# Attention's loop of six blocks a lap replaced by all 64 blocks written out on four engines

### What does this kernel compute?

```python
def attention(fmap, w_qkv, rel_height, rel_width):        # HEADS, DH = 4, 128
    qkv = jnp.einsum('oc,bchw->bohw', w_qkv, fmap)
    q, k, v = map(to_heads, jnp.split(qkv, 3, axis=1))    # b, 4, 4096, 128
    q = q * DH ** -0.5
    sim = jnp.einsum('bhid,bhjd->bhij', q, k)
    sim = sim + rel_pos_bias(q, rel_height, rel_width)
    attn = jax.nn.softmax(sim, axis=-1)
    out = jnp.einsum('bhij,bhjd->bhid', attn, v)
    return out.transpose(0, 1, 3, 2).reshape(b, HEADS * DH, H, W)

x = x + attention(_ln_c(x), ...)
t = _to_tokens(x)                                         # 4096 tokens of 512
mem = number of thresholds below the first normed feature of the token
t = t + sum over k of (mem == k) * (_ln_t(t) @ W[k])      # 8 matrices 512 x 512
```

### What was edited?

The loop is dropped and the part that was written out is extended to all 64 blocks and the two partial ones. `n` and the lap number are then Python numbers on every engine, so all counts waited for are constants and all addresses fixed. `PEELED` is no longer used. The work, its order on each engine, buffers and lags stay.

```diff
@@ -534,7 +534,6 @@
     BEHIND = CPT
-    PEELED = 4
     PAIRS = 3
@@ -620,13 +619,8 @@
         def all_blocks(eng, one):
 
 
-            for n in range(PEELED):
+            for n in range(NBLK + 2):
                 one(n, n, n // LAP)
-            with eng.Fori(0, (NBLK - PEELED) // LAP) as m:
-                for i in range(LAP):
-                    one(m * LAP + PEELED + i, PEELED + i, m + (PEELED + i) // LAP)
-            one(NBLK, NBLK, NBLK // LAP)
-            one(NBLK + 1, NBLK + 1, NBLK // LAP)
```

### What did one profiled run look like?

The page is one execution under the profiler, slowest core; times in us unless marked ns, Lnnn a source line. Parts: engine busy times, 40 slices in busy tenths (PEclk is TensorE's granted clock), DMA queues, the critical chain, the costliest instruction groups (busy, mean ns, idle before and its releaser), DMA issues. The chain is left out here.

```text
span 2116.2 us, 41174 instructions
## 1 busy us (share of the span) xinstructions
PE 1925.2 (91%) x12708; PEld 1358.9 (64%) x12709; DVE 1613.5 (76%) x2737; ACT 1477.0 (70%) x2084; POOL 1092.0 (52%) x675
## 2 busy tenths in 40 slices
PE   5999999899999899999998898998989999982897
PEld 3777776466666566666665566665656666662676
DVE  5443442899989788899898798997878998986664
ACT  3333332889988788889897798987877998883111
POOL 1000001766666566666665566665656665633554
PEclk9999999999999999999999999999999999996899
DMA  4445546999999999999999999999999999996342
GB/s 153 145 139 169 161 137 172 179 187 187 190 171 183 193 203 182 172 188 190 172 186 218 182 181 170 190 190 170 199 213 167 185 183 170 186 186 181 111 147 95
DMA packets 1090416, 369.53 MB, mean 175 GB/s; under 512 B 979070, under 2 KB 1069694, under 8 KB 1090176
## 3 DMA queue, kind: packets, MB, share of 16 engines
q1 hardware_dynamic: 1083776, 347.65, 84.3%
q0 software_dynamic: 6400, 18.92, 2.8%
HBM read 72.84 MB, written 60.85 MB: 63 GB/s over the span
## 5 line engine op out<-in xcount | busy, mean ns | idle before, releaser
L719 POOL TENSOR_TENSOR a_pos<-bias_by_column,bias_by_row 128x1024 f32<-128x1024 f32 x512 | 973.1, 1901 | 867.1 <-DVE a_tops L890 531.9
L906 DVE SCALAR_TENSOR_TENSOR a_r<-a_pair,a_r 128x1024 f16<-128x1024 f32 x512 | 625.0, 1221 | 150.6 <-ACT a_r L848 94.0
L838 ACT ACTIVATE a_pair<-a_rows,a_neg_top,scales 128x1024 f32<-128x1024 f32 x512 | 619.6, 1210 | 81.9 <-DVE a_tops L890 45.9
L890 DVE CUSTOM_DVE_ANT_0 a_rows<-a_pair,a_pos 128x1024 f32<-128x1024 f32 x512 | 623.3, 1217 | 45.7 <-PE a_pair L69 37.2
L848 ACT ACTIVATE a_r<-a_pair 128x1024 f16<-128x1024 f32 x512 | 522.6, 1021 | 74.5 <-DMA a_p<-a_r 27.0
L67 PE MATMUL a_o<-a_p,a_v 128*128 128x256 f16 x1792 | 492.5, 275 | 28.3 <-DMA a_p<-a_r 28.2
L69 PE MATMUL a_o<-a_p,a_v 128*128 128x256 f16 x1792 | 492.4, 275 | 0.0
L68 PE MATMUL a_o<-a_p,a_v 128*128 128x256 f16 x1792 | 492.2, 275 | 0.0
L67 PE MATMUL a_pair<-k,q 128*128 128x512 f16 x1024 | 395.2, 386 | 55.6 <-issue 33.1
L68 PE MATMUL a_pair<-k,q 128*128 128x512 f16 x1024 | 394.6, 385 | 0.0
L69 PE MATMUL a_pair<-k,q 128*128 128x512 f16 x1024 | 394.2, 385 | 0.0
(11 more groups left out here) (154 smaller groups left out, 2302.1 us busy)
## 6 DMA issues: line engine op xcount, KB each, us to landing
rel_products<-p_rel SPq DMA_DIRECT2D x32, 512.0 KB, 3.1
p_x<-x_t SPq DMA_DIRECT2D x8, 1024.0 KB, 6.4
q_halves<-p_out SPq DMA_DIRECT2D x32, 256.0 KB, 2.6
k_halves<-p_out SPq DMA_DIRECT2D x32, 256.0 KB, 2.6
v_halves<-p_out SPq DMA_DIRECT2D x32, 256.0 KB, 2.3
q<-q_halves SPq DMA_DIRECT2D x32, 256.0 KB, 3.9
k<-k_halves SPq DMA_DIRECT2D x16, 512.0 KB, 5.1
a_v<-v_halves SPq DMA_DIRECT2D x16, 512.0 KB, 5.0
```

What stands on the lines that cost most here:

```text
L719: pool.tensor_tensor(pos[c][:, :].rearrange("p (x y) -> p x y", y=SIDE), lw[own][:, k, :].unsqueeze(1).to_broadcast([P, CH // SIDE, SIDE]) ...
L838: act.activation(weights_of(like, s)[:, :], rows[s][:, :], ACT.Exp, bias=neg_top[:, t:t + 1], scale=scales[:, TRUE_LOGITS:TRUE_LOGITS + 1] ...
L890: dve.tensor_tensor_reduce(rows[s][:, :], score_of(like, s)[:, :], pos[c][:, :], 1.0, -3.0e38, ALU.add, ALU.max, tops[:, t, c:c + 1]) \
L906: dve.scalar_tensor_tensor(out=r_both[c][:, :, 1, :], in0=weights_of(like, s)[:, :].rearrange("p (j k) -> p j k", k=P), scalar=2.0 ** P_UP ...
```

### What were the times without the change?

| | before |
|---|---|
| time, median of three runs | 2114.33 us |
| profiled execution: time, span | 2117.96 us, 2116.2 us |
| instructions | 41174 |
| PE (TensorE matmul) busy | 1925.2 us, 91% |
| DVE busy | 1613.5 us, 76% |
| ACT busy | 1477.0 us, 70% |
| POOL busy | 1092.0 us, 52% |
| mean granted TensorE clock | 0.967 |

### What happened to the run time?

Run time went down by 2.4%.

The kernel with all 64 blocks written out takes 2062.77 us (median of four runs, 2059.68 to 2071.63), beside 2116.47 us for the kernel before (median of four): a ratio of 0.9757, interval 0.9734 to 0.9779. That is 53.7 us less.

A forecast was written before the change was run, and what follows sets the result against it. TensorE's back-to-back matmuls were taken to set the attention loop's pace, one step every 2.7 us. 2114 - 54 (back edges) - 2 (arithmetic) + 3 (DMA) gave about 2061 us; predicted 2060, 2035 to 2086 in 8 cases of 10.

The forecast's parts named there:

- nine stops of all engines: Attention loop's nine back edges: all engines stop together; removing them was put at 6 us each, 54 us.
- 2 us for the arithmetic: Attention loop's register arithmetic for counts and addresses goes too: a few microseconds at most, 2 us in the sum.
- the loop's code was fetched as it was executed: Instruction queues: 1.98 and 0.97 MB for 41174 executed instructions, some 70 bytes each, so laps seemed to be fetched already.
- tenfold: Attention code on four engines: written out, it was said to grow about tenfold.
- the way to a slower kernel that was named: Straight code on four engines fetched too slowly: 2 us stall in each of 64 blocks, about 2190 us; slower 0.05.
- the engines stop together: At each back edge the loss is the stretch of the shared pace, not the sum over engines.
- 5.3 us from one gap: DVE's bias steps at one back edge: 8.1 us against 2.8, so 5.3 us an edge, 48 us for nine.
- What was given back: DMA in attention: its queue catches up while engines stop; losing that was taken to cost 3 us or so.

### Why was the prediction right, and two of its terms were not?

**What the loop cost: the jumps back.** It was forecast that dropping the loop saves nine stops of all engines, about 54 us of 2114, and brings 2060 us. Measured are 2062.77 us, 53.7 us less. The main cause is shown: where an engine jumps back to the start of a long lap, it stops until the code there has been fetched, for 3 to 7 us in the kernel before, and the shared pace stops with it, nine times. The forecast had counted these stops but named no reason for them. With five laps of 12 blocks, four jumps instead of nine, the kernel took 2081.36 us, although 3484 of the 3584 additional instructions of the loop, most of them register arithmetic, were still executed. That is 6.4 us a jump, if nothing is put down to the arithmetic. The forecast's 2 us for the arithmetic are not shown: the median gap between bias steps is 2.71 us with it and 2.72 without, and the interval of the times would hide a few microseconds.

**Why the code is fetched again.** The instruction queues moved 240 packets before and 165 after, TensorE's of 16 KB and those of the other engines of 8 KB. A loop on TensorE alone adds 28, one on DVE or on ACT alone 28 each, one on GpSimd alone takes 6 away and costs nothing (2060.6 us). With the loop on TensorE alone each of its nine first stops has a packet in it and ends 1.8 to 2.0 us after that has landed. GpSimd's lap is the shortest, 168 executed instructions beside 359 on DVE, which fits a lap that stays held; the length was not varied on one engine. The Trainium skill, page "Runtime: NRT & Kernel Launch", section "Instruction fetch mechanics", states this as a rule, that fetching ahead is sequential and a jump out of the pages held waits for a fetch; the packets of these runs agree.

It was argued that the loop's code was fetched as it was executed, in every lap. That holds, but for GpSimd: the loop took more packets than the straight code. The code grew five and a half times, though, from 12 blocks written out to 66, and not tenfold as was said; the sum does not use it. With all that code "issue" before TensorE's scores is 3.2 us in all. The same section of the Trainium skill says that the streaming of a long program is mostly hidden, and the trace agrees. So the way to a slower kernel that was named, straight code fetched too slowly beside full DMA engines, did not come, with the DMA share at 1.04 to 1.07 in most of attention.

**One stop shared, not four added.** It was argued that the engines stop together, so that the shared pace is to be counted once. With the loop on TensorE alone the kernel took 2107.57 us, on DVE alone 2099.93, on ACT alone 2068.36, on GpSimd alone 2060.6. By their ratios that is 46, 37, 8 and -2 us, each good to some 7 us, 89 in sum, where all four together cost 51 to 54. With three engines written out and TensorE looping only 0.23% was gained. Writing out TensorE alone was not tried, but DVE's loop, which would have stayed, costs 37 us by itself.

**A jump was sized too small.** The forecast took 5.3 us from one gap between two bias steps of DVE (8.1 against 2.8 us), raised it to 6 by the longest idle spell, and came to 54 us. That was one of the smaller jumps: over the nine the gap was 8.0 to 10.3 us, and the one behind it, left out of the sum, up to 5.9. TensorE stops a second time, before its transposes (11.5 us in eight stops), and that shows in the gap behind. Both gaps over all nine jumps lose 66.3 us to the change, 7.4 each. About a third of it is not idle time: TensorE's busy time for the same 12708 matmuls fell by 21.8 us, as the granted clock fell to 0.74 to 0.91 in 20 us over eight of the nine jumps: after TensorE had stopped, it ran for some 55 us in all at 1.2 instead of 2.4 GHz.

**What was given back was sized too small as well.** 3 us were taken for it; the gaps away from the jumps grew by 11.8 us. TensorE's waits for the transposed weights rose from 28.2 to 35.6 us and for new keys from 6.3 to 7.9. Kernels with the loop on all engines or on TensorE have 28.2, 28.1 and 26.2 us of the former; written out, with one lap or with the loop on GpSimd alone they have 35.6, 33.7 and 34.1; with the loop on DVE or on ACT alone 31.0 and 32.4. That fits transposes that catch up while the engines stop, but was not isolated. The two errors, 12 us more saved and 9 more given back, nearly cancel, so the total came out closer than its parts, which was luck.

### What carries over to other kernels?

In a pipelined loop look for idle spells that "issue" ended and whose count is the number of laps less one, on several engines at once, and price them by the period of the shared pace across the jump and the gap behind it, not by the sum of the idle spells. Fewer, longer laps buy their share: with five laps instead of ten, five of nine jumps fewer, about 60% of the gain came. The engines whose loops cost must be written out together; here that was not needed for GpSimd, whose lap is short. A part may be given back where another resource had used the stops to catch up. The transposing DMA fits that here, but it was not shown.

### What did the runs show of the hardware that was not expected?

- A jump back makes TensorE stop twice: 3.40 us before the first matmuls of the lap, then 1.80 us after one step of scores, with the loop on TensorE alone. Over its nine jumps both stops end 1.5 to 2.0 us after a packet of 16 KB has landed. At that kernel's first jump the matmuls between the stops were 0.22 us apart, at full pace; in the kernel before, after a stop of 4.82 us, one lasted 0.61 us instead of 0.38.
- Each jump of TensorE, DVE or ACT moves about three packets more than straight code does, of 16 KB on TensorE's queue and of 8 KB on that of DVE and ACT, even with a lap of ACT's code, which has 21 activations a block. A GpSimd loop, with 54 operations a lap, moves no packets more but 6 fewer over the whole run.
- ACT is busy 129.3 us of the 145 us between 443 and 588 us of the kernel before, and yet its nine jumps cost about 8 us in all when it alone has the loop ("issue" ended eight idle spells of it, 17.5 us), while those of DVE, busy 132.5 us, cost 37.
- Some 3484 instructions of the loop, most of them register arithmetic, spread over the four engines, leave the median gap between bias steps at 2.71 us, beside 2.72 without them. In the time of the kernel a few microseconds of them would not show.
